# A fused text and image block on one core: second histogram halves in the scores' banks, the last gate on VectorE, one maximum ahead of a reciprocal, and other TensorE fillers

## The diff under test

The second half of the histogram of tiles 22 and 23 goes to the two banks `wide`. The adds and the gate of tile 23 go from GpSimd to VectorE, into parts of the buffer `poss`. In each round of the loop the eight maxima of `topa0(i - 2)` stand before `rs2_(i)`, no longer behind `idxa1(i - 2)`. Fillers are added, removed or resized in the written order of TensorE.

```diff
+        lgs = poss[:, 0:HI * P]
+        lgated = poss[:, HI * P:2 * HI * P].rearrange("p (i t) -> p i t", i=HI)
+        def second(t):
+            return wide if t >= TILES - 2 else hist
-                histogram(1).then_inc(S["hist2"], 1)
+                histogram(1, second(t)).then_inc(S["hist2"], 1)
...
             for i in range(12, 24):            # TensorE
                 ...
                 hist2(i - 7, "hs1", i - 7)
-                warm(7, fourth[:], "gelu", i - 8)
+                warm(10, fourth[:], "gelu", i - 8)
                 hn2T_ps(i - 2, "yn", i - 1)
+                warm(1, fourth[:], "gelu", i - 8)
                 hnT_ps(i, "hn2T", i - 2)
                 ...
                 kt1(i - 5, "ktA3", i - 6)
+                warm(1, wide[:, 0, :], "pos", i)
                 inner_ps(i - 7, "vsq", i - 2)
                 ...
                 hist1(i - 6, "hs2", i - 7)
+                warm(1, fourth[:], "gelu", i - 7)
                 norms_ps(i - 2, "outc", i - 8)
...
-            warm(14, mid[:], "sq", 22)
             hist2(18, "hs1", 18)
...
             kt1(23, "ktA3", 22)
-            warm(4, mid[:], "sq", 23)
+            warm(1, mid[:], "sq", 23)
             kt2(23)
+            warm(1, mid[:], "sq", 23)
             kt3(23)
-            warm(7, mid[:], "sq", 23)
-            hist2(22, "hs1", 21)
+            hist2(22, "scores", 23)
             inner_ps(22, "gelu", 21)
-            hist1(22, "hs2", 22)
+            hist1(22, "hs1", 21)
+            warm(1, mid[:], "sq", 23)
             out_ps(21, "outc", 20)
-            warm(9, mid[:], "sq", 23)
+            warm(4, mid[:], "sq", 23)
             inner_ps(23, "gelu", 22)
-            warm(6, mid[:], "sq", 23)
-            hist2(23, "hs1", 22)
-            warm(4, mid[:], "sq", 23)
-            hist1(23, "hs2", 23)
+            hist2(23, "hs2", 22)
+            hist1(23, "hs1", 22)
+            warm(2, mid[:], "sq", 23)
             out_ps(22, "outc", 21)
-            warm(13, mid[:], "sq", 23)
             out_ps(23, "outc", 22)
...
+            def last_gate():                   # VectorE, behind one_hot(23)
+                f = hs[:, (TILES - 1) % 2].rearrange("p s i t -> p s (i t)")
+                dve.wait_ge(S["hs1"], TILES)
+                dve.wait_ge(S["hs2"], TILES)
+                V.tensor_tensor(lgs, f[:, 0], f[:, 1], ALU.add).then_inc(S["lgs"], 1)
+                dve.wait_ge(S["lgs"], 1)
+                V.tensor_tensor(lgs, lgs, f[:, 2], ALU.add).then_inc(S["lgs"], 1)
+                dve.wait_ge(S["lgs"], 2)
+                dve.wait_ge(S["gelu"], TILES)
+                dve.wait_ge(S["gate"], TILES - 1)
+                V.tensor_tensor(lgated.rearrange("p i t -> p (i t)"), lgs, eact[:], ALU.mult).then_inc(S["gate"], 1)
...
             for i in range(12, 24):            # VectorE
                 ...
                 topa1(i - 2)
+                topa0(i - 2)
                 rs2_(i)
                 zr_(i - 4)
                 nm2_(i)
                 idxa1(i - 2)
-                topa0(i - 2)
...
-            gs1(23)                            # GpSimd
-            gs2(23)
-            gate(23)
```

More of the change, by code:

```diff
@@ L65 @@
 scores topa0 topa1 resta0 resta1 topb0 topb1 idxa0 idxa1 idxb0 idxb1 idx_f shd shm cells late es besta brest bestb blast
-ctexp zs zr sel sz em wn kt1 tmag ktA1 kt2 ktA2 kt3 ktA3 oh_hi P inner_ps gelu hist1 hs1 hist2 hs2 gs1 gs2 gate
+ctexp zs zr sel sz em wn kt1 tmag ktA1 kt2 ktA2 kt3 ktA3 oh_hi P inner_ps gelu hist1 hs1 hist2 hs2 gs1 gs2 gate lgs
 out_ps outc""".split()
@@ L468, in kt3, with histogram @@
                    skip_group_check=True).then_inc(S["kt3"], 1)
-            def histogram(half):
+            def histogram(half, bank):
                 for g in range(NGRP // 2):
@@ L473, in histogram @@
                     for c in range(2):
-                        last = mm(hist[:, g // 8, (g % 8) * 48:(g % 8) * 48 + 48],
+                        last = mm(bank[:, g // 8, (g % 8) * 48:(g % 8) * 48 + 48],
                                   ohlo[:, c * NGRP + group].rearrange("p l q -> p (l q)"),
@@ L482, in hist1 @@
                 empty(pe, prior)
-                histogram(0).then_inc(S["hist1"], 1)
+                histogram(0, hist).then_inc(S["hist1"], 1)
             def hist2(t, *prior):
@@ L494, in out_ps @@
                 for i in range(HI):
-                    last = mm(small[:, 0, :], gated[:, i, :], ups[:, i, :], start=False, stop=(i == HI - 1))
+                    last = mm(small[:, 0, :], (gated[:] if t < TILES - 1 else lgated)[:, i, :], ups[:, i, :], start=False, stop=(i == HI - 1))
                 last.then_inc(S["out_ps"], 1)
@@ L510, in _ @@
             at_ps(0, "pos", 0)
-            warm(4, small[:].rearrange("p a b -> p (a b)"), "hnT", 0)
+            warm(7, small[:].rearrange("p a b -> p (a b)"), "hnT", 0)
             ot_ps(0, "v", 0)
+            warm(2, wide[:, 0, :], "at", 0)
             pe.wait_ge(S["ld_wo"], 16)
@@ L525, in _ @@
             conv1()
+            warm(1, wide[:, 0, :], "pos", 1)
             pe.wait_ge(S["bclT"], 1)
@@ L543, in _ @@
             hnT_ps(2, "yn", 1)
-            warm(4, fifth[:], "bclT", 0)
+            warm(3, fifth[:], "bclT", 0)
             qk_ps(2, "scores", 0)
@@ L550, in _ @@
             v_ps(2, "ot", 1)
+            warm(4, fifth[:], "bclT", 0)
             hn2T_ps(1, "ngm", 0)
@@ L557, in _ @@
             vTb_ps(1)
+            warm(6, fifth[:], "bclT", 0)
             attn_ps(2, "sigma", 1)
@@ L571, in _ @@
             vTa_ps(2, "vsq", 1)
+            warm(3, fifth[:], "bclT", 0)
             attn_ps(3, "sigma", 2)
             vTb_ps(2)
+            warm(3, fifth[:], "bclT", 0)
             scores_ps(2, "at", 3)
+            warm(1, fifth[:], "bclT", 0)
             hnT_ps(4, "yn", 3)
-            warm(5, fifth[:], "bclT", 0)
+            warm(3, fifth[:], "bclT", 0)
             qk_ps(4, "scores", 2)
+            warm(2, fifth[:], "bclT", 0)
             hn2T_ps(3, "hnT", 4)
@@ L585, in _ @@
             kt2(0)
+            warm(2, fourth[:], "vsq", 2)
             kt3(0)
@@ L592, in _ @@
             attn_ps(4, "sigma", 3)
+            warm(4, fifth[:], "ktA3", 0)
             pe.wait_ge(S["wgc"], 1)
@@ L599, in _ @@
             qk_ps(5, "scores", 3)
+            warm(6, mid[:], "ot", 4)
             kt2(1)
@@ L608, in _ @@
             at_ps(5, "pos", 5)
-            warm(6, hist[:, 0, :], "hs2", 0)
+            warm(11, hist[:, 0, :], "hs2", 0)
             ot_ps(5, "v", 5)
@@ L613, in _ @@
             hist2(1, "hs1", 1)
+            warm(5, fifth[:], "ktA3", 1)
             var_ps(4, "ngm", 3)
             inner_ps(2, "gelu", 1)
+            warm(3, fifth[:], "ktA3", 1)
             attn_ps(5, "sigma", 4)
-            warm(6, fifth[:], "ktA3", 1)
+            warm(5, fifth[:], "ktA3", 1)
             vTa_ps(4, "gelu", 2)
@@ L625, in _ @@
             v_ps(6, "sq", 4)
+            warm(3, hist[:, 0, :], "hs2", 1)
             hn2T_ps(5, "ngm", 4)
@@ L635, in _ @@
             attn_ps(6, "sigma", 5)
+            warm(4, fifth[:], "ktA3", 2)
             hist1(2, "hs2", 1)
             scores_ps(5, "at", 6)
+            warm(4, fifth[:], "ktA3", 2)
             hnT_ps(7, "yn", 6)
@@ L649, in _ @@
             hn2T_ps(6, "outc", 2)
+            warm(2, fifth[:], "ktA3", 2)
             qc_ps(6, "ot", 7)
@@ L653, in _ @@
             kt1(3, "ktA3", 2)
+            warm(3, hist[:, 0, :], "hs2", 2)
             vTb_ps(6)
@@ L663, in _ @@
             hn2T_ps(7, "hnT", 8)
-            warm(4, hist[:, 0, :], "hs2", 2)
+            warm(6, hist[:, 0, :], "hs2", 2)
             norms_ps(6, "hn2T", 7)
@@ L675, in _ @@
             attn_ps(8, "sigma", 7)
+            warm(1, wide[:, 0, :], "at", 8)
             hist1(3, "hs2", 2)
             scores_ps(7, "at", 8)
+            warm(2, mid[:], "ot", 8)
             hnT_ps(9, "yn", 8)
             hist2(3, "hs1", 3)
+            warm(2, mid[:], "ot", 8)
             qk_ps(9, "scores", 7)
             norms_ps(7, "hnT", 9)
-            warm(11, mid[:], "ot", 8)
+            warm(14, mid[:], "ot", 8)
             hist1(4, "hs2", 3)
@@ L688, in _ @@
             ot_ps(9, "v", 9)
+            warm(2, fifth[:], "ktA3", 4)
             attn_ps(9, "hn2T", 8)
@@ L691, in _ @@
             vTa_ps(8, "vsq", 7)
+            warm(3, fifth[:], "ktA3", 4)
             var_ps(8, "yn", 9)
+            warm(3, fifth[:], "ktA3", 4)
             hnT_ps(10, "sigma", 8)
@@ L705, in _ @@
             var_ps(9, "ngm", 8)
+            warm(2, hist[:, 0, :], "hs2", 4)
             ot_ps(10, "sq", 9)
@@ L710, in _ @@
             hist1(5, "hs2", 4)
+            warm(3, fifth[:], "ktA3", 5)
             hnT_ps(11, "yn", 10)
@@ L746, in _ @@
             inner_ps(17, "gelu", 16)
-            warm(4, mid[:], "ot", 23)
+            warm(10, mid[:], "ot", 23)
             hn2T_ps(22, "yn", 23)
@@ L750, in _ @@
             kt3(18)
+            warm(2, wide[:, 0, :], "scores", 21)
             var_ps(22, "hn2T", 22)
```

(42 more changed lines are left out.)

## What the kernel has to compute

```python
h = concat([patches(x) @ w.T + b, txt], axis=1)          # 32 steps x (16 + 77) positions x 128
# linear attention over the 32 steps of each position, with a residual and a layer norm
q, k = elu(LN(h) @ Wq.T) + 1, elu(LN(h) @ Wk.T) + 1
h = h + LN(LN(h) + (0.125 * causal_linear_attention(q, k, v)) @ Wo.T) * gamma + beta
# a layer of experts that are picked by product keys
q = LN_per_head(LN(h) @ Wq + bq)                          # 8 heads, two halves of 32
s0, s1 = norm(q0) @ norm(keys0).T, norm(q1) @ norm(keys1).T       # 64 scores in each half
top16 of each half -> top16 of the 16 x 16 sums: fs, index = ix0 + ix1
inner = <LN(h), expert_down[index]>
out   = h + sum(gelu(inner) * softmax(fs) * expert_up[index])
```

## The kernel as it stood

| what | value |
|---|---|
| median of three runs | 726.37 us |
| the profiled execution, its time and its span | 727.27 us, 725.5 us |
| TensorE busy | 617.6 us (85%) |
| VectorE busy | 643.2 us (89%) |
| ScalarE busy | 543.1 us (75%) |
| GpSimd busy | 352.4 us (49%) |
| mean granted TensorE clock | 0.96 |
| last `one_hot` ends | 712.27 us |
| copies of the last histogram half (ScalarE) | 715.36 to 716.23 us |
| gelu of the last tile (ScalarE) | 716.42 to 717.02 us |
| last store issued by ScalarE's last copy, which ends at | 722.20 us |

### Profiler output for the unedited kernel

One profiled execution on the slowest core, in us unless ns is written; L12 is line 12 of the kernel. 1 busy time (PEld: TensorE's weight loads), 2 busy tenths in 40 slices (PEclk: granted clock), 3 DMA queues, 4 the chain that ended last, 5 costly groups with the idle time before them and its releaser, 6 DMA issues.

```text
span 725.5 us, 19710 instructions
## 1 busy us (share of the span) xinstructions
PE 617.6 (85%) x5499; PEld 475.0 (65%) x5554; DVE 643.2 (89%) x5488; ACT 543.1 (75%) x1021; POOL 352.4 (49%) x566
## 2 busy tenths in 40 slices
PE   4798888798888888888988888988889887988987
PEld 3476766566675766777767777767677675555454
DVE  1617999999999997999999999899999999999962
ACT  4577787797778768978988977888978988546542
POOL 2113266355444746456456554545554565434744
PEclk9899999999999989999999999899999999999999
DMA  7300000000000000000000000000000000000000
GB/s 174 138 1 1 1 2 2 5 1 5 7 2 1 2 2 5 6 1 6 5 2 7 5 2 5 5 2 7 5 2 6 5 5 2 5 8 2 3 6 12
DMA packets 9928, 8.43 MB, mean 12 GB/s; under 512 B 2389, under 2 KB 8762, under 8 KB 9690
## 3 DMA queue, kind: packets, MB, share of 16 engines
q1 hardware_dynamic: 9818, 7.16, 3.8%
HBM read 5.63 MB, written 1.52 MB: 10 GB/s over the span
## 4 chain that ended last, share of the span: by engine, by line
DVE 57%; ACT 16%; PE 16%; issue 6%; POOL 1%; ACTq 0%; DVEq 0%; POOLq 0%
DVE ohlo L1763 10%; DVE rest L1647 8%; DVE idx L1657 7%; DVE idx L1662 6%; DVE top L1642 5%; DVE top L1652 5%; DVE wh L1765 4%; PE wide L423 3%; PE wide L346 2%; DVE crest L1726 2%; DVE clast L1740 2%; DVE ctop L1733 2%; PE mid L394 1%; DVE ctop L1720 1%; DVE ohhi L1759 1%
## 5 line engine op out<-in xcount | busy, mean ns | idle before, releaser
L1763 DVE TENSOR_SCALAR ohlo<-kt 128x256 bf16<-128x256 bf16 x768 | 106.3, 231 | 0.0
L2194 POOL TENSOR_TENSOR cell<-sv 128x32 f32<-128x32 f32 (+3 forms) x240 | 75.0, 353 | 63.7 <-issue 51.0
L2161 POOL TENSOR_TENSOR qks<-negs,poss 128x1024 f32<-128x1024 f32 x24 | 57.0, 2375 | 53.1 <-ACT negs L930 24.7
L1657 DVE FIND_INDEX8 idx<-top,scs 128x8 uint32<-128x64 f32 x384 | 75.6, 218 | 0.1
L1662 DVE FIND_INDEX8 idx<-top,rest 128x8 uint32<-128x64 f32 x384 | 75.7, 219 | 0.0
L1647 DVE MATCH_REPLACE8 rest<-top,scs 128x64 f32<-128x64 f32 x384 | 75.1, 206 | 0.0
L346 PE MATMUL wide<-hnTs,wqk 128*128 128x128 f32 x384 | 56.3, 309 | 1.8 <-ACT hnTs L916 1.3
L346 PEld LDWEIGHTS wide<-hnTs,wqk 128*128 128x128 f32 x384 | 53.7, 224 | 4.0 <-ACT hnTs L916 2.5
L1048 ACT ACTIVATE hs<-hist 128x384 f32<-128x384 f32 x96 | 41.6, 489 | 17.1 <-PE hist L474 17.1
L1642 DVE MAX8 top<-scs 128x8 f32<-128x64 f32 x384 | 52.1, 208 | 2.3 <-ACT scs L993 1.7
L423 PE MATMUL wide<-kbd,vTs 128*128 128x256 f32 x192 | 52.3, 420 | 0.9 <-ACT vTs L977 0.8
(11 more groups left out here) (197 smaller groups left out, 1839.4 us busy)
## 6 DMA issues: line engine op xcount, KB each, us to landing
hs<-in_xT_dram SPq DMA_DIRECT2D x1, 1536.0 KB
out_dram<-out_sb SPq DMA_DIRECT2D x93, 16.0 KB, 1.5
h_all<-in_txt_dram SPq DMA_DIRECT2D x4, 240.0 KB, 5.0
wqk<-in_wqkT_dram SPq DMA_DIRECT2D x1, 512.0 KB, 3.8
wtok<-in_tok_wT_dram SPq DMA_DIRECT2D x1, 384.0 KB
h_all<-in_txt_dram SPq DMA_DIRECT2D x4, 64.0 KB, 2.2
wv<-in_wvT_dram SPq DMA_DIRECT2D x1, 256.0 KB, 4.0
fwq<-in_ffn_wq_dram SPq DMA_DIRECT2D x1, 256.0 KB
```

The lines of the kernel that those rows point to most:

```text
L1657: last = V.max_index(idx[:, n, 0:8], top[:, n, 0:8], scs[:, t % 2, n, :])
L1763: V.tensor_scalar(ohlo[:, :, i, :], lo, i - MIDDLE, None, ALU.is_equal)
L2161: G.tensor_tensor(qks[:].rearrange("p c i -> p (c i)"), negs[:], poss[:], ALU.add).then_inc(S["qk"], 1)
L2194: last = G.tensor_tensor(c[:, :, first:first + rows * cols].rearrange("p m (a b) -> p m a b", a=rows), lists[:, :, 0, a:a + rows].rearrang ...
```

## Expected

The prediction took VectorE to bound the loop and a chain of single steps behind the last tables to bound the end. It summed 726.4 - 2.3 (end) - 3.0 (fillers), maxima counted as nothing, to about 721 us, range 714 to 727 us.

## On the chip

Run time went down by 0.71%.

The changed kernel takes 720.9 us as the median of 10 runs (718.65 to 724.06), against 726.27 us for the kernel before (10 runs, 724.09 to 728.27). The ratio is 0.9929, with a 95% interval of 0.9907 to 0.9950. The profiled execution took 719.79 us, with a span of 718.0 us.

What follows compares the result with a forecast made beforehand.

Steps and rivals of the forecast that it cites:

- The fillers: In the loop, mostly where TensorE waited: keep the clock up in one or two slow rounds of about 2 us, 3 us in all.
- The maxima ahead of the reciprocal: In the loop: save at most 2.8 us of waits, delay the next tile's layer norm by about 1 us; counted as nothing.
- the strongest way to no gain: In the loop: delayed norm and longer fillers exceed 0.8 us of slack; twelve rounds wait 0.5 us each, ending at about 730 us.
- The end: Behind the last tables: last tile's adds and gate on VectorE, histogram halves back to back in different banks; about 2.3 us sooner.
- the last product wait for the copy of tile 22's output: At the end: gate ready at about 717.7 us, so the last output product waits for this copy, ending at 718.08 us.
- separate banks bring nothing for tile 22: Near the end: no gain from tile 22's separate banks, since other matmuls already filled the gap between its histogram halves.

## Looking back

### Why the sum was right and its terms were not

The main cause of the gain is the fillers. They cut the stretches in which TensorE ran at the lower of its two clock levels, 1.2 GHz in place of 2.4 GHz. With the changed fillers alone the kernel took 715.63 us against 725.69 us, and in the loop from 290 to 600 us VectorE's idle time fell from 8.31 us to 0.69 us. The whole change won only 5.4 us (726.27 to 720.9 us), because the maxima that were moved ahead of the reciprocal gave back 5.3 us. The Trainium skill says in "TensorE: Matmul & The Clock Gate" (section "Part 1: The HAM clock gate") that the clock takes one of two rates, set by how busy the engine has lately been. The traces agree on the two rates: windows that lie wholly inside such a stretch show a granted clock of 0.50, and those wholly outside 1.00.

**The total: right.** The forecast was 721 us, and 720.9 us were measured. But the three terms behind it were wrong in size or in their cause, and the errors cancelled, so that the total came out this close was luck.

**The fillers: right mechanism, wrong size.** The prediction counted on one or two of the slow rounds, 3 us in all. It should have counted all of them. The profile of before had eight stretches at the lower level between 290 and 600 us, and with the changed fillers there was none. VectorE's idle time in the loop was the bound to read, 8.31 us, and 7.6 us of it came back there. The term measured 10.1 us over the whole kernel. The first 1.6 us, up to the first tables, can't be given to the fillers: a kernel that kept the old ones there was 1.4 us ahead at the same place.

**The maxima ahead of the reciprocal: the failed step.** The prediction saw that they save at most 2.8 us of waits and delay the next norm by about 1 us, and set both to nothing. Alone they made the kernel take 741.48 us against 725.69 us. With the maxima put back behind the indices, the changed kernel went from 720.9 to 715.61 us. The waits ahead of the reciprocal, which the move was to cover, fell by only 0.8 us in the changed kernel. The prediction also named this delay as the strongest way to no gain, but with another mechanism: rounds that grow longer because the slack of 0.8 us is used up. That is not what happened. In the changed kernel eight of eleven rounds ran at a clock of 1.00 and took 25.92 us on average (25.6 to 26.3 us), as with the maxima put back. The loss in the loop, 3.8 us, stood in the three rounds in which the clock fell, and VectorE waited for the attention product in those three only:

```profile
DVE stats L1629 <- PE small L387: 3.1, 3, 1.5
```

With the maxima moved alone the loop's mean clock was 0.90, and VectorE idled there for 25.84 us (in the slowest of four executions).

How the maxima bring the clock down is not settled. They lengthened TensorE's waits for the norm (10.1 to 13.2 us in the loop when moved alone, 6.1 to 9.9 us with the other fillers). But three more fillers in that place, in the changed kernel, shortened this wait from 9.9 to 3.5 us and left the time where it was, 719.96 us; the wait moved to the copy of the output, which went from 3.9 to 9.3 us. Nor does the total of waits explain it: the waits listed for TensorE in the loop add to 29.2 us with the fillers alone, where the clock never fell, and to 23.4 us in the changed kernel, where it fell three times. Nor does the longest single wait. The two kernels without a fall in the loop (the fillers alone, and the change with the maxima put back) had no wait above 0.8 us there, and the others had one of 1.1 to 1.8 us; but in the changed kernel the clock stayed at 1.00 behind all six waits of 1.18 to 1.20 us, and in the 14 us ahead of each of its three falls (at 434, 461 and 488 us) no listed wait was above 0.65 us. Here are one of the six waits, and the 14 us ahead of the second fall:

```profile
522.50 0.30 PE L393 MATMUL small<-ident,hn2s 128*128 128x128 f32 x1 [1.19 <-ACT yns L989]
```

```profile
447.00:461.00 14.00, 13.30 (x135) 10.30 (x133) 14.00 (x117) 13.89 (x24) 7.66 (x7) 1.00 0.02 6
```

So the runs show that the order of the maxima costs clock, but not through which wait.

**The end: the part behind the last tables right in size, the part ahead of them missed.** The prediction was 2.3 us from moving the last gate to VectorE and splitting the banks. From the last table product to the end it was 2.12 us. The wait that ended last was another one, though: the prediction had the last product wait for the copy of tile 22's output, and it waited for the gate, which was ready at 712.96 us, 0.25 us behind that copy. The gate came 7.8 us after the start of the tables' last product in place of the predicted 7.2 us, as the two histogram halves took 1.46 us each and not 0.98 and 0.96 us. The change also thinned the fillers around the last loads of tile 23's keys, and the prediction did not look at that. TensorE then idled, the clock fell, and the product between tile 22's histogram halves took 2.08 us where it had taken 1.16 us. The tables of tile 23 came 2.11 us later. With the new end alone the kernel took 727.17 us against 725.69 us, which is no gain; with the old fillers put back into the changed kernel it took 718.42 us in place of 720.9 us, and the stretch from tile 22's tables to the end 23.6 us in place of 25.3 us. The remark that separate banks bring nothing for tile 22 held at full clock: then the tables were 10.36 us apart, against 10.35 us before.

### What to carry to other kernels

Where a second engine sets the pace and TensorE's clock falls now and then, take that engine's idle time over the whole loop as the bound for what fillers can win, and not that of one or two rounds. A reorder that costs its own engine nothing can still cost the clock of another: here eight maxima of 1 us in all, ahead of a reciprocal, cost 5 to 16 us. Where an order is changed at a critical end, weigh the fillers that go with as much care as the steps that move. No run put the three lessons together: the new fillers in the loop, the maxima left where they were and the old fillers at the end should come to about 714 us, an estimate from the 715.6 us without the maxima less the 1.7 us that the end won with its old fillers.

### What the runs showed of the hardware

The clock fell without a long pause. In the loop of the kernel before no listed wait of TensorE was longer than 1.2 us, and the engine was busy for 273.87 of 310 us; still it fell eight times (from 529 to 533 us, for one). At the end the fall came late, and the lower level lasted from 693 to 700 us. These windows of the changed kernel, 2 us each, show TensorE busy for 0.77 and 0.28 us, and then a clock of 0.50 when the work came back:

```profile
690.00:692.00 2.00, 0.77 (x4) 0.21 (x3) 2.00 (x16) 1.52 (x5) 0.00 (x0) 1.00 0.00 0
692.00:694.00 2.00, 0.28 (x1) 0.10 (x1) 2.00 (x7) 1.41 (x5) 0.14 (x1) 0.82 0.03 7
694.00:696.00 2.00, 1.50 (x33) 1.43 (x33) 0.44 (x1) 0.01 (x1) 1.92 (x2) 0.50 0.14 33
```

Where GpSimd and VectorE both worked on two inputs in SBUF, the operation that began second lasted longer. In the changed kernel with the old fillers at the end, the timeline shows GpSimd's gate and the adds of the last gate side by side, and then the same operations in the changed kernel itself:

```profile
707.36 0.69 DVE L1815 TENSOR_TENSOR poss<-hs 128x512 f32<-128x512 f32 x1 [2.78 <-ACT hs L1087]
707.38 1.80 POOL L2292 TENSOR_TENSOR gated<-gs,eact 128x512 f32<-128x512 f32 x1
708.09 1.63 DVE L1817 TENSOR_TENSOR poss<-poss,hs 128x512 f32<-128x512 f32 x1
```

```profile
709.69 1.27 POOL L2291 TENSOR_TENSOR gated<-gs,eact 128x512 f32<-128x512 f32 x1
...
710.65 0.86 DVE L1814 TENSOR_TENSOR poss<-hs 128x512 f32<-128x512 f32 x1 [3.74 <-ACT hs L1086]
...
711.54 0.69 DVE L1816 TENSOR_TENSOR poss<-poss,hs 128x512 f32<-128x512 f32 x1
```

The gate took 1.80 us where it took 1.27 us in the changed kernel, and the second add 1.63 us where it took 0.69 us. The first add, which began 0.02 us ahead of the gate, kept its 0.69 us. In the changed kernel the first add began while the gate still ran, and took 0.86 us. The Trainium skill says in "VectorE: DVE Perf Modes" (section "Two Vector instructions with no wait between them") that VectorE shares the second SBUF read interface, over which an operation with two SBUF inputs reads one of them, with GpSimd. The trace agrees in so far as the later one of two overlapping operations lasted longer; it does not show where they met.
